# A state space scan on one core: u, projection and residual at other steps, gated products and statistics behind a product

## The chip, the cores and the metric

The kernel runs on one core of a Trainium2 chip. A core has five engines with a queue each: PE (matmul), DVE (vector), ACT (scalar functions), POOL (general) and SP, which here only starts transfers. They are synchronised by semaphores. The metric is the device time of one execution in microseconds. The kernel before takes 3232.26 us, the median of three runs (3231.24 to 3233.75).

## The reference

64 sequences of 750 x 64 numbers become 250 tokens of 128 features, then pass two Mamba layers (one forward, one on the reversed sequence), two norms and a residual. The last layer of the reference adds a one-hot pattern whose target columns lie outside of the 128 features, so it leaves only h plus its norm. Cut to what matters:

```python
h = tok(x)                                   # (64, 250, 128)
z = layernorm(h)
def mamba(x):
    xi, z_ = split(x @ in_proj.T)            # 256 inner features each
    xc = silu(conv(xi))                      # 4 taps
    dt, Bm, Cm = split(xc @ x_proj.T)        # rank 8, 16 states, 16 states
    delta = softplus(dt @ dt_w.T + dt_b)
    # per feature and state, over 250 steps:
    s = exp(delta * A) * s + delta * Bm * xc
    y = sum_n(s * Cm) + xc * Dv
    return (y * silu(z_)) @ out_proj.T
q = layernorm((mamba_f(z) + flip(mamba_b(flip(z)))) * 0.5 + z) * g + b
h = h + q
out = h + layernorm(h)
```

## The kernel before

The 64 sequences are taken two at a time: 32 chunks of 500 columns. Each chunk has two phases, the forward direction (even, d = 0) and the backward one (odd, d = 1), so there are 64 phases, and a pair of phases is a chunk. A phase has 16 units, numbered k in the phase and n over the program. A unit scans two of the 16 states of one half of the 256 features, a tile of 128 x 1000.

What a unit passes through: ACT makes the decays (`decay`, L726, three units ahead); PE fills g with B (`fill_g`); for half of the units (k = 0 to 3, 6, 7, 10, 11) the fill is B alone, and DVE multiplies it by u (`times_b`, L963, "product" below); for the others, with the pair r in TURNED, ACT has made w = u B (`make_w`, L670) and PE transposes it into g. DVE scans (`scan`, L976), POOL multiplies by C (`times_c`, L874), and PE adds the states up (`add_up`, three units later). g has two tiles: the fill of unit n + 1 waits for the scan of n - 1. There are five tiles of decays and five of states.

Around the units the next phase is prepared, each part at a step of the table of constants at L42 to L48: conv at k = 0 to 3, gates at 4 (PE matmuls L390, which need the banks that ACT's silus free), x_proj, dt and softplus at 5 to 7, the splits of B into bf16 parts on POOL at 7 and 8 (L837, L843), u (POOL, L851), its transposes (PE, `turn_u`) and their copies (ACT, L657), y back to features at 8 and 9, and the gated product y x gate (DVE, `gated`, L989) at 10 and 11 with the phase before. Once in a pair: the turn of the next chunk's z, the projection of the chunk before in two parts (`out_proj`, L450; ACT copies the halves, L688), then add z (POOL), norm q, residual (POOL, three operations), norm of the output, store. Each norm is statistics and aggregates on DVE (`statistics`), `power` on POOL (four or five operations on 125 x 4), and four activations on ACT.

All of these orders are written out: each engine runs the same loop over m and k, and in a step does what the table puts there, in the order of its own code. A step (d, k) is of a pair. PE does the fill first, then the table's parts, then the add-up; POOL first `times_c(n - 1)`, then the table's parts. Two PSUM banks (`m_ps`) serve all of the small parts in turn, in the order of the table; a part waits until the part two before it has been read.

Of the kernel before, what the change touches and what calls it, by code (L numbers as in the profile page):

```python
# [16 lines left out]
NCH = SEQS // SC  # L17
# [23 lines left out]

CONV, GATES, XPROJ, DT, SOFTPLUS, BT, Y0, Y1, U0, U1, UT0, UT1, PARTS, GATED0, GATED1 = 0, 4, 5, 6, 7, 6, 8, 9, 9, 10, 12, 13, 7, 10, 11  # L42
YT = (2, 3)

TURN, TAIL0, TAIL1, TOKENS = (0, 11), (0, 13), (0, 15), (1, 15)
STATS_Z, POW_Z, NORM_Z = (0, 1), (0, 3), (0, 7)
ADD_Z, STATS_Q, POW_Q, NORM_Q = (1, 6), (1, 7), (1, 8), (1, 9)
RESIDUAL, STATS_OUT, POW_OUT, NORM_OUT, STORE = (1, 10), (1, 12), (1, 13), (1, 15), (1, 15)  # L48

# [86 lines left out]
def audio_tower_kernel(nc, x_t, tok_w, tok_b, dirs, ln_g, ln_b, eye, eye3, minus_eye, out):  # L136


    with ExitStack() as ctx:  # L139
# [673 lines left out]
        def _(pool):  # L813
# [66 lines left out]

            def residual(c):

                if c == 0:
                    pool.wait_ge(loaded[1], LOADED[1])
                pool.wait_ge(q_ready, c + 1)
                pool.tensor_tensor(s[:], s[:], spread(lng), ALU.mult).then_inc(h1_step, 1)
                pool.wait_ge(h1_step, 2 * c + 1)
                pool.tensor_tensor(s[:], s[:], spread(lnb), ALU.add).then_inc(h1_step, 1)
                pool.wait_ge(h1_step, 2 * c + 2)
                pool.tensor_tensor(s[:], s[:], h0[c % 3][:], ALU.add).then_inc(h1_ready, 1)  # L890
# [10 lines left out]
            for m in range(PHASES):  # L901
                i, d = divmod(m, 2)
                front = m + 1 < PHASES
                for k in range(UNITS):
# [34 lines left out]
        def _(dve):  # L939
# [73 lines left out]
            for m in range(PHASES):  # L1013
                i, d = divmod(m, 2)
                for k in range(UNITS):
                    n = UNITS * m + k
                    if m > 0 and k in (GATED0, GATED1):
                        gated(m - 1, 0 if k == GATED0 else 1)
                    if (k // 2) not in TURNED:
                        times_b(n)  # L1020
                    scan(n)
                    if n == 1:
                        negate_second()
                    if i + 1 < NCH and (d, k) == STATS_Z:
                        wait_drained(dve, "tokens", i + 1, 0)
                        dve.wait_ge(z_ready, i + 1)
                        statistics(0, h0[(i + 1) % 3], i + 1)
                    if i > 0 and (d, k) == STATS_Q:
                        dve.wait_ge(s_ready, i)
                        if i > 1:  # L1030
                            dve.wait_ge(q_ready, i - 1)
                        statistics(1, s, i - 1)
                    if i > 0 and (d, k) == STATS_OUT:
                        dve.wait_ge(h1_ready, i)
                        if i > 1:
                            dve.wait_ge(out_ready, i - 1)
# [96 lines left out]
```

## Time and profile before

| | |
|---|---|
| profiled execution, whole | 3230.57 us |
| its span, first to last instruction | 3228.5 us |
| busy PE, DVE, ACT, POOL | 2932.0, 3015.3, 2999.4, 2935.3 us |
| mean granted clock of PE | 0.964 |
| scans (L976) | 1024, 2225 ns each |
| products with C (L874) | 1022, 2312 ns each |
| products with u (L963) | 512, 1188 ns each |
| gated products (L989) | 128, 651 ns each |
| u on POOL (L851) | 128, 1244 ns each |
| splits (L837, L843) | 64 each, 1015 and 1010 ns |

Four engines are busy over 90% of the span, and each for another reason. The span is 100 us of start, 31 pairs of the same length, and an end of 60 us. In a timeline a row is a run of like instructions: start, time from the first's start to the last's end, engine, line, what it writes and reads, how many, and in brackets the idle time before it with what ended that. Instructions on DVE and POOL overlap by some hundredths, so a row's start is the better ruler than its length.

### The profile page before, as it was taken

To read this page: it belongs to the slowest core of one execution; us is meant where nothing else is said; L and a number is where in the kernel's file an instruction comes from. 1 tells how busy PE (TensorE), PEld (TensorE's weight loads), DVE (VectorE), ACT (ScalarE), POOL (GpSimd) and SP (SyncE) were. 2 spreads that over 40 slices of the span, in tenths; PEclk is the share of its full clock that TensorE was granted. 3 is DMA by queue.
4 is the path that set the end of the run, shared out by engine and by line. 5 is a ranking of instruction groups with operands and counts; after the bars stand their busy time and mean duration, and the time that the engine had idled before them with its cause. 6 is when DMAs were issued, how large, how long until landed. Compare 5 with 4: busy or idle time off the path is not lost. (4 is left out here: it accounts for less than half of the span.)

```text
span 3228.5 us, 53223 instructions
## 1 busy us (share of the span) xinstructions
PE 2932.0 (91%) x18304; PEld 2233.1 (69%) x18304; DVE 3015.3 (93%) x2473; ACT 2999.4 (93%) x5626; POOL 2935.3 (91%) x1817
## 2 busy tenths in 40 slices
PE   7899999999999999999999999999999999999886
PEld 4676776776767767677677677676776776776765
DVE  5999999999999999999999999999999999999998
ACT  6999999999999999999999999999999999999995
POOL 4899999999999999999999999999999999999996
PEclk8999999999999999999999999999999999999998
DMA  3223222223222232222222222322222322222221
GB/s 90 95 78 99 92 92 92 90 86 98 93 86 91 84 99 92 92 92 82 93 92 92 92 92 78 99 92 92 92 79 97 96 95 90 87 84 99 87 88 58
DMA packets 102212, 290.52 MB, mean 90 GB/s; under 512 B 11376, under 2 KB 36155, under 8 KB 101947
## 3 DMA queue, kind: packets, MB, share of 16 engines
q1 hardware_dynamic: 101947, 287.12, 27.2%
q8 instruction: 150, 2.46, 0.3%
q14 instruction: 115, 0.94, 0.1%
HBM read 276.84 MB, written 10.24 MB: 89 GB/s over the span
## 5 line engine op out<-in xcount | busy, mean ns | idle before, releaser
L874 POOL TENSOR_TENSOR hc<-hc,c_all 128x1000 f32<-128x1000 f32 x1022 | 2343.1, 2312 | 214.3 <-DVE hc L976 213.9
L976 DVE TENSOR_TENSOR_SCAN hc<-da,g_ps 128x1000 f32<-128x1000 f32 x1024 | 2244.2, 2225 | 130.3 <-PE g_ps L348 60.3
L726 ACT ACTIVATE da<-delta,a_neg 128x498 f32<-128x498 f32 x2048 | 1331.3, 699 | 4.6 <-DVE hc L976 3.8
L348 PEld LDWEIGHTS y_ps<-ident,hc 128*125 128x125 f32 x8192 | 1049.1, 194 | 272.2 <-issue 182.4
L348 PE MATMUL y_ps<-ident,hc 128*125 128x128 f32 x8192 | 1117.6, 281 | 18.3 <-POOL hc L874 17.2
L670 ACT ACTIVATE w<-ut,bt 125x256 f32<-125x256 f32 x2048 | 891.9, 496 | 0.5 <-ACT bt L651 0.2
L348 PE MATMUL g_ps<-ident,w 125*128 125x125 f32 x4096 | 566.7, 284 | 225.3 <-DVE hc L976 214.1
L348 PEld LDWEIGHTS g_ps<-ident,w 125*128 125x128 f32 x4096 | 463.2, 146 | 272.6 <-DVE hc L976 251.4
L963 DVE TENSOR_TENSOR g_ps<-u,g_ps 128x1000 f32<-128x1000 f32 x512 | 608.4, 1188 | 39.1 <-PE g_ps L489 22.5
L381 PE MATMUL m_ps<-zt,convw 128*128 128x500 f32 x1024 | 475.8, 587 | 1.1 <-DVE a_neg L1007 1.1
L381 PEld LDWEIGHTS m_ps<-zt,convw 128*128 128x128 f32 x1024 | 189.9, 191 | 153.8 <-issue 124.1
L711 ACT ACT_TABLE_LOAD x191 | 245.1, 1283 | 3.4
L488 PE MATMUL g_ps<-dbl,pick 96*128 96x500 bf16 x512 | 199.0, 389 | 7.1 <-DVE hc L976 6.9
L489 PE MATMUL g_ps<-dbl,pick 96*128 96x500 bf16 x512 | 196.5, 384 | 0.0
L851 POOL TENSOR_TENSOR u<-delta,xc 128x500 f32<-128x500 f32 x128 | 159.2, 1244 | 0.8 <-ACT delta L643 0.8
L625 ACT ACTIVATE gate<-m_ps 128x500 f32<-128x500 f32 x128 | 75.2, 587 | 74.7 <-PE m_ps L390 74.7
L390 PE MATMUL m_ps<-zt,inw 128*128 128x500 f32 x256 | 123.0, 601 | 11.7 <-ACT xc L618 11.7
L404 PE MATMUL m_ps<-dbl,dtw 8*128 8x500 f32 x256 | 132.4, 622 | 0.1
L427 PE MATMUL m_ps<-xc,skipw 128*128 128x500 f32 x256 | 128.5, 584 | 0.0
L450 PEld LDWEIGHTS m_ps<-outw,yg 128*125 128x125 f32 x992 | 115.4, 187 | 15.1 <-ACT ut L657 10.1
L450 PE MATMUL m_ps<-outw,yg 128*125 128x128 f32 x992 | 120.5, 275 | 5.6 <-ACT ut L657 5.6
L397 PE MATMUL m_ps<-xc,xpw 128*104 128x500 f32 x256 | 117.8, 581 | 0.0
(76 smaller groups left out, 2159.5 us busy)
## 6 DMA issues: line engine op xcount, KB each, us to landing
c_all<-c_rows SPq DMA_DIRECT2D x512, 500.0 KB, 3.6
xin<-x_t SPq DMA_DIRECT2D x32, 375.0 KB, 7.5
out<-out_sb SPq DMA_DIRECT2D x31, 250.0 KB
c_rows<-dbl SPq DMA_DIRECT2D x64, 31.2 KB, 1.6
c_all<-f_conv_w SPq DMA_DIRECT2D x1, 512.0 KB
c_all<-b_conv_w SPq DMA_DIRECT2D x1, 512.0 KB
out<-out_sb SPq DMA_DIRECT2D x2, 125.0 KB
hc<-f_in_w SPq DMA_DIRECT2D x1, 128.0 KB
```

Of the source, the lines that this page charges most:

```text
L348: return pe.matmul(dst, src, ident[0:rows, 0:rows], start=first, stop=last, is_transpose=True, skip_group_check=True)
L381: mm = pe.matmul(columns(m), convw[d][:, k, db * 128:(db + 1) * 128], moving, start=k == 0, stop=k == TAPS - 1)
L450: mm = pe.matmul(m[0:TP, j * DM:(j + 1) * DM], yg[n // 2][:, n % 2, at:at + TP], outw[:, n // 2, n % 2, :], start=n == 0, stop=n == 3)
L488: pe.matmul(g[:, LEAD:BANK], pick[:, 2 * r, :], upper(dbl[p % 2][0:K2, :]), start=True, stop=True)
L489: pe.matmul(g[:, BANK:BANK + TC], pick[:, 2 * r + 1, :], upper(dbl[p % 2][0:K2, :]), start=True, stop=True).then_inc(b_filled, 1)
L670: op = act.activation(w[w_index(p, r) % WRING][:, e, j, :], ut[p % 2][:, j, :], ACT.Copy, scale=bt[p % 2][:, j, 2 * r + e:2 * r + e + 1])
L711: act.add_instruction(mybir.InstLoadActFuncSet(name=nc.get_next_instruction_name(), act_func_set_id=which, ins=[], outs=[]))
L726: op = act.activation(states(da[n % RING])[j].rearrange("p (s t) -> p s t", s=SC)[:, :, 1:T], steps, ACT.Exp, scale=a_neg[:, p % 2, db, 2 ...
L851: pool.tensor_tensor(u[p % 2][:, db, :], delta[p % 2][:, db, :], xc[p % 3][:, db, :], ALU.mult).then_inc(u_ready, 1)
L874: pool.tensor_tensor(hc, hc, c_all[:, pair % CRING].rearrange("p n t -> p (n t)"), ALU.mult).then_inc(hc_ready, 1)
L963: dve.tensor_tensor(g, u[p % 2][:, db, :].unsqueeze(1).broadcast_to([128, 2, TC]), g, ALU.mult).then_inc(dbx_ready, 1)
L976: dve.tensor_tensor_scan(h[n % HRING][:], da[n % RING][:], across(g_ps[n % 2]), 0.0, ALU.mult, ALU.add).then_inc(scanned, 1)
```

## The change

The table puts u at k = 8, 9 (from 9, 10), its transposes at 10, 11 (from 12, 13), the turn of z at 13 (from 11), the two parts of the projection at 12, 14 (from 13, 15). Norm q's steps move to the start of the odd phase: add z 0 (from 6), statistics 2, aggregates 3 (both at 7), power 4 (from 8), ACT's part 8 (from 9). The residual is cut in three functions at k = 9, 10, 11 (all at 10). The output's statistics and aggregates go to 13 (from 12), power to 14 (from 13). `statistics` is cut into `statistics` and `mean_var`. In DVE's loop the product now comes first, then the gated product, z's and q's statistics or aggregates, then the scan; the output's stay behind the scan.

```diff
-CONV, GATES, XPROJ, DT, SOFTPLUS, BT, Y0, Y1, U0, U1, UT0, UT1, PARTS, GATED0, GATED1 = 0, 4, 5, 6, 7, 6, 8, 9, 9, 10, 12, 13, 7, 10, 11
+CONV, GATES, XPROJ, DT, SOFTPLUS, BT, Y0, Y1, U0, U1, UT0, UT1, PARTS, GATED0, GATED1 = 0, 4, 5, 6, 7, 6, 8, 9, 8, 9, 10, 11, 7, 10, 11
-TURN, TAIL0, TAIL1, TOKENS = (0, 11), (0, 13), (0, 15), (1, 15)
+TURN, TAIL0, TAIL1, TOKENS = (0, 13), (0, 12), (0, 14), (1, 15)
...
-            def residual(c):
+            def residual_gain(c):
...
                 pool.wait_ge(q_ready, c + 1)
                 pool.tensor_tensor(s[:], s[:], spread(lng), ALU.mult).then_inc(h1_step, 1)
+
+            def residual_bias(c):
+
                 pool.wait_ge(h1_step, 2 * c + 1)
                 pool.tensor_tensor(s[:], s[:], spread(lnb), ALU.add).then_inc(h1_step, 1)
+
+            def residual_add(c):
+
                 pool.wait_ge(h1_step, 2 * c + 2)
                 pool.tensor_tensor(s[:], s[:], h0[c % 3][:], ALU.add).then_inc(h1_ready, 1)
...
+                    if (k // 2) not in TURNED:
+                        times_b(n)
                     if m > 0 and k in (GATED0, GATED1):
                         gated(m - 1, 0 if k == GATED0 else 1)
-                    if (k // 2) not in TURNED:
-                        times_b(n)
-                    scan(n)
-                    if n == 1:
-                        negate_second()
                     if i + 1 < NCH and (d, k) == STATS_Z:
                         wait_drained(dve, "tokens", i + 1, 0)
                         dve.wait_ge(z_ready, i + 1)
                         statistics(0, h0[(i + 1) % 3], i + 1)
+                    if i + 1 < NCH and (d, k) == MEAN_Z:
+                        mean_var(0, i + 1)
                     if i > 0 and (d, k) == STATS_Q:
...
                         statistics(1, s, i - 1)
+                    if i > 0 and (d, k) == MEAN_Q:
+                        mean_var(1, i - 1)
+                    scan(n)
+                    if n == 1:
+                        negate_second()
```

DVE in an odd phase, units 6 to 13, before (L963 is the product, L976 the scan, L989 the gated product, BN_STATS and BN_AGGR the statistics and aggregates):

```order
L963 TENSOR_TENSOR g_ps<-u,g_ps 128x1000
L976 SCALAR_TENSOR_TENSOR hc<-da,g_ps 128x1000
L949 BN_STATS stats<-s 125x6 x4
L953 BN_AGGR meanvar<-stats 125x2 x4
L976 SCALAR_TENSOR_TENSOR hc<-da,g_ps 128x1000 x2
L989 TENSOR_TENSOR yg<-gate,m_ps 128x500
L963 TENSOR_TENSOR g_ps<-u,g_ps 128x1000
L976 SCALAR_TENSOR_TENSOR hc<-da,g_ps 128x1000
L989 TENSOR_TENSOR yg<-gate,m_ps 128x500
L963 TENSOR_TENSOR g_ps<-u,g_ps 128x1000
L976 SCALAR_TENSOR_TENSOR hc<-da,g_ps 128x1000 x2
L949 BN_STATS stats<-s 125x6 x4
```

DVE in an odd phase after the change, units 7 to 13 (L976 is now the product, L989 the scan, L1002 the gated product):

```order
L976 TENSOR_TENSOR g_ps<-u,g_ps 128x1000
L989 SCALAR_TENSOR_TENSOR hc<-da,g_ps 128x1000 x3
L976 TENSOR_TENSOR g_ps<-u,g_ps 128x1000
L1002 TENSOR_TENSOR yg<-gate,m_ps 128x500
L989 SCALAR_TENSOR_TENSOR hc<-da,g_ps 128x1000
L976 TENSOR_TENSOR g_ps<-u,g_ps 128x1000
L1002 TENSOR_TENSOR yg<-gate,m_ps 128x500
L989 SCALAR_TENSOR_TENSOR hc<-da,g_ps 128x1000 x3
L959 BN_STATS stats<-s 125x6 x4
L966 BN_AGGR meanvar<-stats 125x2 x4
```

The gated products stand between product and scan, norm q's statistics are gone from here (units 2 and 3 now), and the output's come one scan later.

PE in an even phase, steps 11 to 15, before (g_ps rows are fills, y_ps rows add-ups, ident,u the transposes of u, ident,z the turn of z, L450 the projection):

```order
L348 MATMUL g_ps<-ident,w 128x125 x8
L367 MATMUL m_ps<-ident,z 128x125 x4
L348 MATMUL y_ps<-ident,hc 125x128 x8
L348 MATMUL g_ps<-ident,w 128x125 x8
L348 MATMUL m_ps<-ident,u 125x128 x4
L348 MATMUL y_ps<-ident,hc 125x128 x8
L348 MATMUL g_ps<-ident,w 128x125 x8
L348 MATMUL m_ps<-ident,u 125x128 x4
L450 MATMUL m_ps<-outw,yg 125x128 x8
L348 MATMUL y_ps<-ident,hc 125x128 x8
L348 MATMUL g_ps<-ident,w 128x125 x8
L348 MATMUL y_ps<-ident,hc 125x128 x8
```

PE in the same steps after the change, from step 11 to step 14:

```order
L348 MATMUL g_ps<-ident,w 128x125 x8
L348 MATMUL m_ps<-ident,u 125x128 x4
L348 MATMUL y_ps<-ident,hc 125x128 x8
L348 MATMUL g_ps<-ident,w 128x125 x8
L450 MATMUL m_ps<-outw,yg 125x128 x8
L348 MATMUL y_ps<-ident,hc 125x128 x8
L348 MATMUL g_ps<-ident,w 128x125 x8
L367 MATMUL m_ps<-ident,z 128x125 x4
L348 MATMUL y_ps<-ident,hc 125x128 x8
L348 MATMUL g_ps<-ident,w 128x125 x8
L450 MATMUL m_ps<-outw,yg 125x128 x8
L348 MATMUL y_ps<-ident,hc 125x128 x8
```

u's transposes are done by step 11, and a step holds one of projection, turn of z and projection.

POOL in an odd phase after the change, from the splits of step 8 to the output's norm (hc rows are products with C, u rows u, s rows the residual):

```order
L843 TENSOR_TENSOR dbl<-dbl 32x500
L851 TENSOR_TENSOR u<-delta,xc 128x500
L874 TENSOR_TENSOR hc<-hc,c_all 128x1000
L851 TENSOR_TENSOR u<-delta,xc 128x500
L886 TENSOR_TENSOR s<-s,lng 125x512
L874 TENSOR_TENSOR hc<-hc,c_all 128x1000
L891 TENSOR_TENSOR s<-s,lnb 125x512
L874 TENSOR_TENSOR hc<-hc,c_all 128x1000
L896 TENSOR_TENSOR s<-s,h 125x512
L874 TENSOR_TENSOR hc<-hc,c_all 128x1000 x3
L822 TENSOR_SCALAR minus_mean<-meanvar 125x4
```

Before, norm q's four small operations stood behind the first row, and the three rows of s together before the last three products with C; three products then lay ahead of the last row as now, but numbers 10 to 12 where it is now 11 to 13.

## Rows read from the trace of the kernel before

**Rows 1.** Windows: busy time, number of instructions; PE, PEld, DVE, ACT, POOL, clock
```profile
1485.73:1584.67 98.94, 91.10 (x575) 69.63 (x574) 93.60 (x77) 93.73 (x177) 91.98 (x57) 0.97 0.28 91
...
sum 3067.14, PE 2821.67 PEld 2154.44 DVE 2900.98 ACT 2904.33 POOL 2842.14; mean PE 91.02 PEld 69.50 DVE 93.58 ACT 93.69 POOL 91.68
```

**Rows 2.** Timeline of DVE, 1500 to 1610 us
```profile
1501.09 0.84 DVE L949 BATCH_NORM_STATS2 stats<-s 125x6 f32<-125x128 f32 x4
1501.97 0.38 DVE L953 BATCH_NORM_AGGREGATE meanvar<-stats 125x2 f32<-125x6 f32 x4
...
1506.51 0.65 DVE L989 TENSOR_TENSOR yg<-gate,m_ps 128x500 f32<-128x500 f32 x1
1507.08 1.20 DVE L963 TENSOR_TENSOR g_ps<-u,g_ps 128x1000 f32<-128x1000 f32 x1
1508.41 2.24 DVE L976 TENSOR_TENSOR_SCAN hc<-da,g_ps 128x1000 f32<-128x1000 f32 x1
...
1517.52 0.87 DVE L949 BATCH_NORM_STATS2 stats<-s 125x6 f32<-125x128 f32 x4 [0.70 <-POOL s L890]
...
1544.48 1.20 DVE L963 TENSOR_TENSOR g_ps<-u,g_ps 128x1000 f32<-128x1000 f32 x1
...
1561.66 8.62 DVE L976 TENSOR_TENSOR_SCAN hc<-da,g_ps 128x1000 f32<-128x1000 f32 x4
1572.22 2.24 DVE L976 TENSOR_TENSOR_SCAN hc<-da,g_ps 128x1000 f32<-128x1000 f32 x1 [1.94 <-PE g_ps L348]
...
1593.07 1.21 DVE L963 TENSOR_TENSOR g_ps<-u,g_ps 128x1000 f32<-128x1000 f32 x1 [0.48 <-PE g_ps L489]
```

**Rows 3.** Timeline of PE, same stretch
```profile
1510.70 1.07 PE L348 MATMUL g_ps<-ident,w 125*128 125x125 f32 x8 [1.96 <-DVE hc L976]
...
1568.38 1.98 PE L450 MATMUL m_ps<-outw,yg 128*125 128x128 f32 x16 [0.20 <-ACT ut L657]
...
1571.07 1.02 PE L348 MATMUL g_ps<-ident,w 125*128 125x125 f32 x8
...
1592.36 0.39 PE L488 MATMUL g_ps<-dbl,pick 96*128 96x500 bf16 x1
```

**Rows 4.** Timeline of POOL, same stretch
```profile
1504.67 0.24 POOL L822 TENSOR_SCALAR minus_mean<-meanvar 125x4 f32<-125x4 f32 x1
...
1506.56 2.33 POOL L874 TENSOR_TENSOR hc<-hc,c_all 128x1000 f32<-128x1000 f32 x1
...
1513.51 1.27 POOL L886 TENSOR_TENSOR s<-s,lng 125x512 f32<-125x512 f32 x1
...
1524.40 0.24 POOL L822 TENSOR_SCALAR minus_mean<-meanvar 125x4 f32<-125x4 f32 x1
...
1526.33 0.20 POOL L829 TENSOR_TENSOR shift<-minus_mean,rstd 125x4 f32<-125x4 f32 x1
1526.48 13.66 POOL L874 TENSOR_TENSOR hc<-hc,c_all 128x1000 f32<-128x1000 f32 x6
```

**Rows 5.** Timeline of ACT, same stretch
```profile
1526.88 1.64 ACT L705 ACTIVATE out_sb<-s,shift,gain 125x128 f32<-125x128 f32 x4
...
1539.99 1.25 ACT L618 ACTIVATE xc<-m_ps,convb 128x500 f32<-128x500 f32 x2
...
1565.65 0.90 ACT L670 ACTIVATE w<-ut,bt 125x256 f32<-125x256 f32 x2
...
1588.96 1.25 ACT L618 ACTIVATE xc<-m_ps,convb 128x500 f32<-128x500 f32 x2
```

**Rows 6.** Windows of PE: length, busy, granted clock, DMA share, GB/s
```profile
459.22:462.31 3.09, 3.09 (x12) 0.70 0.46 143
...
1512.00:1515.00 3.00, 1.64 (x8) 0.50 0.41 161
1515.00:1518.00 3.00, 3.00 (x16) 0.50 0.02 9
...
1561.00:1564.00 3.00, 1.32 (x13) 1.00 0.52 165
```

**Rows 7.** Timeline of DVE, 440 to 500 us
```profile
464.19 4.37 DVE L976 TENSOR_TENSOR_SCAN hc<-da,g_ps 128x1000 f32<-128x1000 f32 x2 [1.58 <-PE g_ps L348]
```

More of the change, by code:

```diff
@@ L38 @@
 BY_DVE = 2
-CONV, GATES, XPROJ, DT, SOFTPLUS, BT, Y0, Y1, U0, U1, UT0, UT1, PARTS, GATED0, GATED1 = 0, 4, 5, 6, 7, 6, 8, 9, 9, 10, 12, 13, 7, 10, 11
+CONV, GATES, XPROJ, DT, SOFTPLUS, BT, Y0, Y1, U0, U1, UT0, UT1, PARTS, GATED0, GATED1 = 0, 4, 5, 6, 7, 6, 8, 9, 8, 9, 10, 11, 7, 10, 11
 YT = (2, 3)
-TURN, TAIL0, TAIL1, TOKENS = (0, 11), (0, 13), (0, 15), (1, 15)
-STATS_Z, POW_Z, NORM_Z = (0, 1), (0, 3), (0, 7)
-ADD_Z, STATS_Q, POW_Q, NORM_Q = (1, 6), (1, 7), (1, 8), (1, 9)
-RESIDUAL, STATS_OUT, POW_OUT, NORM_OUT, STORE = (1, 10), (1, 12), (1, 13), (1, 15), (1, 15)
+TURN, TAIL0, TAIL1, TOKENS = (0, 13), (0, 12), (0, 14), (1, 15)
+STATS_Z, MEAN_Z, POW_Z, NORM_Z = (0, 1), (0, 2), (0, 3), (0, 7)
+ADD_Z, STATS_Q, MEAN_Q, POW_Q, NORM_Q = (1, 0), (1, 2), (1, 3), (1, 4), (1, 8)
+RESIDUAL, STATS_OUT, MEAN_OUT, POW_OUT, NORM_OUT, STORE = ((1, 9), (1, 10), (1, 11)), (1, 13), (1, 13), (1, 14), (1, 15), (1, 15)
 W_ACT = {2: [(-2, 4), (-1, 4)], 4: [(0, 2), (1, 2), (2, 2), (3, 2)], 6: [(6, 3), (7, 2), (8, 3)], 7: [(9, 3), (10, 3), (11, 2)]}
@@ L924, in _ @@
                             power(1, i - 1)
-                        if (d, k) == RESIDUAL:
-                            residual(i - 1)
+                        if (d, k) == RESIDUAL[0]:
+                            residual_gain(i - 1)
+                        if (d, k) == RESIDUAL[1]:
+                            residual_bias(i - 1)
+                        if (d, k) == RESIDUAL[2]:
+                            residual_add(i - 1)
                         if (d, k) == POW_OUT:
@@ L950, in statistics, with mean_var @@
                 op.then_inc(ln_step[n], 1)
+            def mean_var(n, c):
                 dve.wait_ge(ln_step[n], 2 * c + 1)
@@ L994, in _ @@
             statistics(0, h0[0], 0)
+            mean_var(0, 0)
             dve.wait_ge(loaded[0], LOADED[0])
@@ L1037, in _ @@
                         statistics(2, s, i - 1)
+                    if i > 0 and (d, k) == MEAN_OUT:
+                        mean_var(2, i - 1)
             dve.wait_ge(scanned, TOTAL)
```

## The prediction

> **What bounds the kernel now.** I read the windows of one pair of phases first, then the waits by engine, then each engine's timeline over one pair near the middle. The windows show the pattern: 31 stretches of 98.94 us with nearly the same busy time in each, DVE 93.6, ACT 93.7, POOL 92.0, PE 91.1 us [rows 1]. No engine has more than 8% of air, so the pair's length is set by a ring of waits through several engines, and the reader has to look for that ring, not for the busiest engine. A "unit" below is one scan; a phase has 16 of them, k = 0 to 15; an even phase (d = 0) and an odd phase (d = 1) make a pair.
>
> DVE shows three waits in a pair [rows 2]: 0.70 us for POOL's s before the statistics of the output, 1.94 us for PE's fill of g before scan 15 of the even phase, 0.48 us before product 6 of the odd phase. ACT never waits for DVE's scans in this stretch; it loses its time at PE, where it comes to gates, u's transposes and projections a little early. POOL is without a gap from the odd phase's unit 7 on to the end of the next even phase.
>
> The ring I find, counted from product 6 of the even phase (1544.48): DVE runs on to the odd phase; POOL takes over there, because its own work behind the scans is longer than DVE's (products with C, splits, u, three residual operations, two norms' small operations); POOL's last norm lets ACT start the output's normalisation (shift ends at 1526.33 + 0.20 = 1526.53, ACT starts at 1526.88, so only 0.35 us of slack [rows 4, 5]); ACT then has unbroken work to the end of the two silus (1539.99 + 1.25 = 1541.24, 14.36 us after 1526.88 [rows 5]); PE's gate matmuls wait for the silus, and the next fill of g stands behind them in PE's order. Where ACT is the late one, product 6 starts 1593.07 - (1588.96 + 1.25) = 2.86 us after the silus' end [rows 2, 5].
>
> **The change part by part.**
>
> *Gated products between product and scan.* Product to scan is 1.33 us (1507.08 to 1508.41) although the product lasts 1.20; an instruction that waits for nothing starts 0.08 us before the end of the one in front (four scans of 2.24 us take 8.62, so 2.155 each) [rows 2]. So the wait on the product's completion costs 1.33 - 1.12 = 0.21 us, and the gated product (0.57 from start to next start) now fills it. A unit with a gated product goes from 4.05 to 1.12 + 0.57 + 2.155 = 3.84 us, four times a pair: 0.84 us. The Trainium skill's page "VectorE: DVE Perf Modes", section "The DRAIN you can't avoid", has it that a chain of Vector instructions with a semaphore after each takes as long as one without. By that rule this term would be nothing; the trace's 1.33 against 1.12 disagrees, and that case is a rival below.
>
> *Statistics.* Before, the norms of z and q each cost 0.88 + 0.30 us between two scans, with a bubble after each of the two products beside them [rows 2]. Now the stats lie behind one product and the aggregates behind the next: units of 1.12 + 0.8 + 2.155 = 4.07 and 1.12 + 0.3 + 2.155 = 3.57. Against 2 x 3.48 + 1.18 that is 0.5 us saved for z and 0.5 for q. The output's statistics only move one unit later and keep their 1.18 us.
>
> *Residual.* POOL's three operations stood together at k = 10 behind product with C number 9 (1513.51 on [rows 4]), and DVE waited 0.70 us for the last. Now they lie one behind each of numbers 8, 9, 10, and the statistics come after scan 13. POOL ends the last one 28.3 us after scan 3 of the odd phase by the sum below, and DVE asks at about 28: I take 0.2 us of wait left, bounds 0 and 0.7.
>
> *u, its transposes and the projection on PE.* The even phase had u's second transpose and the first projection in one step. By PE rows, projection and add-up take 1571.07 - 1568.38 = 2.69 us, a fill reaches the scan 1572.22 - 1571.07 = 1.15 us after it starts and, where it is the short one, the product 0.71 us after (1592.36 to 1593.07) [rows 2, 3]. The new order from the end of scan 11 (time 0): fill 13 at 0.1, projection and add-up to 3.7, fill 14, so scan 14 at 4.9 where DVE was ready at 4.3; fill, transposes of z, add-up to 5.9, fill 15, scan 15 at 7.06 against 7.05; fill, projection, add-up to 9.5, product 16 at 10.2 against 9.2. Together 1.6 us in place of 1.94. The price is a new wait: u's transposes at k = 10 and 11 need the y bank which the gated product of the same unit frees, so PE stands about 1.4 and 0.8 us there, with an add-up and then a fill queued behind. Neither is late: the fill needs the scan's end, which comes after. ACT makes two copies of u ahead of the w of pair 7 and drops the copy of z, 0.47 us later in balance; that w ended at 1565.65 + 0.90 = 1566.55 [rows 5], so 3.7 us after scan 11 by the new count: just when fill 14 asks. Bounds for the stall: 1.0 to 2.5.
>
> *POOL's norms.* The norm of q moves ahead (k = 8 to 4), the output's norm moves behind one more product with C (k = 13 to 14). Nothing is taken off POOL. From the end of scan 3 of the odd phase POOL has [rows 4]: 11 products with C at 13.66 / 6 = 2.27 (numbers 3 to 13) 25.0, norm q 1506.56 - 1504.67 = 1.9, two splits of 1.0 and two u of 1.2 (by their means in the table of the profile), three residual operations of 1.2, the last norm 1526.53 - 1524.40 = 2.1, and 0.3 to start and to reach ACT: 37.3 us. None of it waits for DVE, whose scans are ahead all along (scan 7 ends at 11.3, POOL comes to it at 12.1). ACT would arrive at about 35.8 and now stands 1.5 us, with the whole next phase's exponentials, w and silus queued behind.
>
> **The sum.** DVE from product 6 (even) to the end of scan 3 (odd): units 6, 7 6.96; 8, 9 4.31; 10, 11 7.68; 12 to 15 8.62 + 1.6; 0, 1 6.96; 2 and 3 4.07 + 3.57: 43.8. POOL 37.3. ACT 14.36. To the next product 2.86. Ring: 98.3, and I take 98.2 since overlaps of 0.05 at the three hand-overs are counted whole. That is 0.7 us less than 98.94, for 31 pairs [rows 1]: 22 us. Against the profiled execution's 3230.57 us (span 3228.5): 3208.5. The median of the runs shown is 1.7 above that execution: **3210**.
>
> DVE alone would need 98.94 - 0.84 - 1.0 - 0.5 - 0.34 - 0.48 = 95.8, so most of what DVE saves is expected to turn up as a wait at product 6 and as ACT's wait for POOL's last norm.
>
> **Rivals.**
>
> *A: the ring through POOL isn't closed.* If POOL's last norm reaches ACT when ACT comes (35.8 instead of 37.3), the pair falls by 1.5 more to 96.7: 31 x 2.2 = 68 us, 3164. For it: DVE's saving alone is 3.1 us. Against it: POOL's durations hardly vary and its order is fixed.
>
> *B: laying work behind a product gains nothing.* The DVE part of the ring holds two gated units and q's two, 4 x 0.21 and a little: 0.9 us back, ring 99.1, 31 x 0.16 = 5 us over before, 3237. Against it: the 0.21 us stands at every product of the timeline.
>
> *C: the clock, the slower side.* In odd phases PE's granted clock is 0.50, the lower of its two levels, for at least the 6 us from 1512 to 1518, after PE had stood idle 1.96 us for a scan's end; it is 1.00 in the even phase's like place [rows 3, 6]. In the odd phase the slow stretch makes nobody late. The clock also fell at 459 us, with PE busy on small matmuls, and there DVE waited 1.58 us [rows 6, 7]. Now both phases have the same broken idle in units 10 and 11. If the clock falls there in the even phase, the two projections run at 1.2 GHz: 6 us at half speed leave 3 us of work undone, all of it on DVE's path, since PE already is the late one there. The change loses from about one pair in four (0.7 / 3.0); at half the pairs it is +0.8 us a pair, 3257, at all of them +2.3, 3303. For it: PE's work is scattered over units 10 and 11. Against it: the longest gap becomes the 1.4 us before u's transposes, and two pieces of work that lay at 12 and 13 now fill 10 and 11.
>
> *D: the moves change nothing* that the ring sees, 3232.
>
> **How the numbers follow.** Forecast 0.48 (own range 3191 to 3224: the stall's bounds are -0.6 us, 19 us down, and +0.9, of which I count half, 14 us, since w would have to be late as well), A 0.20, B 0.12, C 0.14, D 0.06. What a measurement can tell from no change is 0.2%, 6.5 us. Faster: 0.43 of the forecast's 0.48, and A: 0.63. Same: 0.04 of the forecast, D, 0.08 of B: 0.18. Slower: C, 0.04 of B, 0.01 of the forecast: 0.19. The range reaches into A on one side and most of the way to C's half case on the other: 3158 to 3248.
>
> **What would show it.** Right: pairs of about 98.2 us; product to scan without the 0.13 us gap where a gated product lies between; DVE's wait for s down to 0.2; ACT's wait for POOL's shift before the output's normalisation at 1.5 us in every pair; DVE waits of 1 to 2 us before the even phase's product 6 and of 0.6 and 1.0 before scan 14 and product 0. Wrong: no wait of ACT for shift (A), unchanged length of the units with a gated product (B), granted clock of 0.50 in the even phase's units 11 to 14 (C).

## The result and the profile after

The kernel after takes 3266.69 us (median of four runs, 3265.22 to 3272.43) against 3231.75 us for the one before in the same measurement (3230.05 to 3233.75): ratio 1.0113, 95% interval 1.01 to 1.0125. It is slower by 35 us, 1.1%. The forecast was 3210 with 3158 to 3248 around it: a gain was forecast, and a loss came.

The head of the page of after: the span, then busy time, share and instructions of each engine.

```profile
span 3266.0 us, 53223 instructions
PE 2951.0 (90%) x18304; PEld 2217.6 (68%) x18304; DVE 2993.9 (92%) x2473; ACT 2993.9 (92%) x5626; POOL 2935.0 (90%) x1817
```

DVE is busy 21 us less than before: where an instruction no longer waits for the one in front, the two overlap by some hundredths. ACT is busy 5.5 us less, POOL has what it had; PE is busy 19 us more with the same matmuls, and yet its mean granted clock is higher, 0.972 against 0.964. Both totals leave open where in the program the clock is low; the windows show it.

The windows of three pairs of phases that follow each other, taken from the start of norm q's activations on ACT to the next such start (columns as in [rows 1]: length, then busy time of PE, PEld, DVE, ACT, POOL, then PE's granted clock, DMA share and GB/s):

```profile
1421.49:1523.10 101.61, 92.66 (x575) 69.50 (x573) 93.05 (x77) 93.65 (x177) 91.95 (x58) 0.97 0.29 89
1523.10:1623.15 100.05, 91.12 (x562) 68.55 (x560) 91.44 (x75) 93.57 (x177) 91.89 (x58) 0.97 0.29 90
1623.15:1721.58 98.43, 91.35 (x587) 68.64 (x586) 94.40 (x79) 93.51 (x178) 91.93 (x58) 1.00 0.28 92
```

Before, the pairs repeated at 98.94 [rows 1]. After, there are three lengths, 98.4, 100.05 and 101.6, and they differ by 1.6 us each. The clock column names what they differ in: the pair of 98.43 has a clock of 1.00 throughout. In windows of 2 us the pair of 100.05 has one stretch at the lower clock of 0.50 (1.2 GHz) that matters, and the pair of 101.6 has two; "a fall" below is the start of such a stretch. One lies 33 to 35 us behind the pair's start, at step 4 of the even phase (gates); the other 41 to 45 us behind it, at steps 6 to 9 (projection of dt, transposes of B). In the 29 pairs from 218.26 to 3130.26 there are 21 of the first kind and 15 of the second; five pairs have neither. (2912.0 - 29 x 98.39) / 36 = 1.6 us for each.

The account against before: 29 pairs at a mean of 100.41, against 99.01 before over the same number, are 41 us more; start and end together are 3 us less; the spans differ by 37.5 us.

The waits of after (engine, tile, line, what ended the wait: us in total, times, longest):

```profile
ACT out_sb L705 <- POOL shift L829: 73.2, 31, 13.5
PE m_ps L390 <- ACT xc L618: 55.3, 31, 3.2
DVE g_ps L976 <- PE g_ps L489: 136.9, 110, 5.2
DVE stats L959 <- POOL s L896: 17.2, 25, 1.0
```

The same four of before:

```profile
ACT out_sb L705 <- POOL shift L829: 13.5, 5, 10.3
PE m_ps L390 <- ACT xc L618: 11.7, 33, 3.9
DVE g_ps L963 <- PE g_ps L489: 22.5, 33, 6.6
DVE stats L949 <- POOL s L890: 20.6, 30, 0.7
```

The first three rise together and are one chain: ACT stands for POOL's last norm in every pair, PE's gate matmuls then stand for ACT's silus, and DVE's product stands for the fill behind the gates. In the pair from 1523.10, two rows of ACT, three of PE and one of DVE (start, length, engine, line, tile, count, and in brackets the idle time before and what ended it):

```profile
1542.98 1.65 ACT L705 ACTIVATE out_sb<-s,shift,gain 125x128 f32<-125x128 f32 x4 [2.01 <-POOL shift L829]
1556.11 1.24 ACT L618 ACTIVATE xc<-m_ps,convb 128x500 f32<-128x500 f32 x2
...
1553.91 1.07 PE L348 MATMUL g_ps<-ident,w 125*128 125x125 f32 x8
1556.84 2.71 PE L390 MATMUL m_ps<-zt,inw 128*128 128x500 f32 x4 [1.86 <-ACT xc L618]
...
1561.06 0.50 PE L488 MATMUL g_ps<-dbl,pick 96*128 96x500 bf16 x1
...
1561.89 1.20 DVE L976 TENSOR_TENSOR g_ps<-u,g_ps 128x1000 f32<-128x1000 f32 x1 [3.78 <-PE g_ps L489]
```

The same place in the pair without a fall:

```profile
1643.07 1.65 ACT L705 ACTIVATE out_sb<-s,shift,gain 125x128 f32<-125x128 f32 x4 [1.74 <-POOL shift L829]
1656.20 1.25 ACT L618 ACTIVATE xc<-m_ps,convb 128x500 f32<-128x500 f32 x2
...
1654.83 1.07 PE L348 MATMUL g_ps<-ident,w 125*128 125x125 f32 x8
1656.93 1.96 PE L390 MATMUL m_ps<-zt,inw 128*128 128x500 f32 x4 [1.03 <-ACT xc L618]
...
1659.60 0.39 PE L488 MATMUL g_ps<-dbl,pick 96*128 96x500 bf16 x1
...
1660.31 1.20 DVE L976 TENSOR_TENSOR g_ps<-u,g_ps 128x1000 f32<-128x1000 f32 x1 [1.29 <-PE g_ps L489]
```

From the start of the gates to the start of the fill, the same twelve matmuls take 1561.06 - 1556.84 = 4.22 us in the one and 1659.60 - 1656.93 = 2.67 us in the other: 1.55 us, near the 1.6 us between the pairs. Windows of PE over the two places (length, busy time, granted clock):

```profile
1555.00:1557.00 2.00, 0.16 (x1) 1.00 0.02 8
1557.00:1559.00 2.00, 2.00 (x4) 0.72 0.00 0
1559.00:1561.00 2.00, 2.00 (x9) 0.50 0.72 214
...
1657.00:1659.00 2.00, 2.00 (x7) 1.00 0.00 0
```

PE stands 1.86 us, starts, and is soon at half speed. Before, PE came to the gates without a wait:

```profile
1541.19 1.86 PE L390 MATMUL m_ps<-zt,inw 128*128 128x500 f32 x4
```

Before had low stretches too, around units 11 to 13 of nearly every odd phase [rows 6]. They made nobody late: most last 6.8 us and three only 3.4, and the pairs with either take 98.9. After has none there. That is how the mean clock could rise while the kernel became slower: the falls moved from a place with slack to places on the ring.

### The profile page after: what moved, and what is told of

It is laid out like the page before. It is cut to its first block, busy times and chain, and to the rows that moved or that the text cites. A ratio compares the mean times of both kernels' runs of the same rounds, so it can differ in the third digit from the quotient of the medians.

```text
span 3266.0 us, 53223 instructions
## 1 busy us (share of the span) xinstructions
PE 2951.0 (90%) x18304; PEld 2217.6 (68%) x18304; DVE 2993.9 (92%) x2473; ACT 2993.9 (92%) x5626; POOL 2935.0 (90%) x1817
## 4 chain that ended last, share of the span: by engine, by line
DVE 29%; PE 24%; ACT 21%; issue 16%; POOL 10%; DVEq 0%; DMA 0%; POOLq 0%; ACTq 0%; SPq 0%
DVE hc L989 20%; DVE g_ps L976 9%; ACT da L726 8%; POOL hc L874 7%; PE y_ps L348 6%; PE g_ps L348 5%; ACT w L670 5%; PE m_ps L390 4%; PE m_ps L450 3%; PE m_ps L381 2%; ACT L711 2%; ACT L618 1%; ACT out_sb L705 1%; POOL rstd L825 1%; ACT yts L680 1%
## 5 line engine op out<-in xcount | busy, mean ns | idle before, releaser
L989 DVE TENSOR_TENSOR_SCAN hc<-da,g_ps 128x1000 f32<-128x1000 f32 x1024 | 2243.4, 2224 | 78.5 <-PE g_ps L348 33.2
L976 DVE TENSOR_TENSOR g_ps<-u,g_ps 128x1000 f32<-128x1000 f32 x512 | 608.9, 1189 | 152.8 <-PE g_ps L489 136.9
L348 PE MATMUL g_ps<-ident,w 125*128 125x125 f32 x4096 | 558.3, 281 | 134.6 <-DVE hc L989 91.5
L390 PE MATMUL m_ps<-zt,inw 128*128 128x500 f32 x256 | 147.5, 703 | 55.3 <-ACT xc L618 55.3
L348 PE MATMUL m_ps<-ident,u 128*125 128x128 f32 x512 | 82.4, 283 | 43.9 <-DVE yg L1002 42.8
L450 PE MATMUL m_ps<-outw,yg 128*125 128x128 f32 x992 | 118.6, 273 | 0.0
L705 ACT ACTIVATE out_sb<-s,shift,gain 125x128 f32<-125x128 f32 x124 | 51.1, 482 | 73.2 <-POOL shift L829 73.2
```

The lines of the kernel that those rows point to most:

```text
L348: return pe.matmul(dst, src, ident[0:rows, 0:rows], start=first, stop=last, is_transpose=True, skip_group_check=True)
L390: pe.matmul(columns(m), inw[d][:, db * 128:(db + 1) * 128], moving, start=True, stop=True).then_inc(job_filled, 1)
L450: mm = pe.matmul(m[0:TP, j * DM:(j + 1) * DM], yg[n // 2][:, n % 2, at:at + TP], outw[:, n // 2, n % 2, :], start=n == 0, stop=n == 3)
L976: dve.tensor_tensor(g, u[p % 2][:, db, :].unsqueeze(1).broadcast_to([128, 2, TC]), g, ALU.mult).then_inc(dbx_ready, 1)
L989: dve.tensor_tensor_scan(h[n % HRING][:], da[n % RING][:], across(g_ps[n % 2]), 0.0, ALU.mult, ALU.add).then_inc(scanned, 1)
```

## The experiments

Two theories stood at the start. **Theory 1**: POOL's last norm, one product with C too late, holds ACT; ACT holds PE at the gates; PE's clock falls behind that wait, and the fall, not the wait, makes the loss. **Theory 2**: the new order of u, turn and projection on PE loses the time. The later runs ask how long the ring is without the falls. The kernel before was measured again beside each group of runs: 3231.34, 3232.18 and 3231.65 us; each ratio is against those.

### POOL's last norm one product earlier

```diff
-RESIDUAL, STATS_OUT, MEAN_OUT, POW_OUT, NORM_OUT, STORE = ((1, 9), (1, 10), (1, 11)), (1, 13), (1, 13), (1, 14), (1, 15), (1, 15)
+RESIDUAL, STATS_OUT, MEAN_OUT, POW_OUT, NORM_OUT, STORE = ((1, 9), (1, 10), (1, 11)), (1, 13), (1, 13), (1, 13), (1, 15), (1, 15)
```

> The changed kernel with one number moved: POOL's norm of the output at step 13 of the odd phase again, behind product with C number 12 and not 13; all else as after. Theory 1 (ring plus clock): in the changed kernel ACT stands 2.0 us a pair for POOL's last norm, comes late to the next even phase's silus, PE stands 1.9 us for them at its gate matmuls, its granted clock falls in that gap in most pairs, and DVE waits up to 3.8 us at product 6. With the norm 2.3 us earlier ACT's wait before the output's normalisation is under 0.4 us, PE's gap before the gates under 0.6 us, the falls at step 4 go, a pair takes 96.7 to 97.6 us and the kernel 3165 to 3200 us. Theory 2 (the loss is in PE's new steps for u and the projection): 3255 to 3270, no better than the changed kernel.

Measured: 3163.17 us (3162.36 to 3165.04), ratio 0.979 (0.9776 to 0.9805). One number in the table is worth 103 us; the time is just under the 3165 to 3200 expected of theory 1. Windows of a pair without and of one with a fall, and ACT's wait:

```profile
1379.28:1475.62 96.34, 89.39 (x575) 67.15 (x573) 92.84 (x77) 93.34 (x177) 91.69 (x58) 1.00 0.30 93
1475.62:1573.50 97.88, 90.92 (x575) 68.78 (x573) 93.11 (x77) 93.47 (x177) 91.87 (x58) 0.98 0.30 92
...
ACT out_sb L705 <- POOL shift L829: 10.6, 2, 10.4
```

ACT's wait is gone but for the first pair, no fall is left at the gates, and a fall at steps 6 to 9 is left in 6 of 29 pairs. So the placement of POOL's last norm makes the loss, and it also hides a gain of 2% that the rest of the change brings. Of the 103 us, 29 x (98.39 - 96.34) = 59 are the clean pair (without a fall at either place), and most of the other 44 are falls that no longer come; whether the falls come of the wait is for the next run.

### The wait kept, the fall taken away

PE does one fill twice, in the even phases' unit 5, before it reports the fill done. That is more work for PE, put into the gap ahead of the gates. The wait that is kept is ACT's for POOL; PE's own stand becomes shorter by the second fill.

```diff
-                    for e in range(2):
+                    for e in 2 * [0, 1] if k == 5 and p % 2 == 0 and p > 0 else [0, 1]:
```

> The changed kernel with PE doing one fill of g twice in each even phase: the one for unit 5, just ahead of the gate matmuls, with the same data, before it is reported. That is 0.9 us more work for PE in a place where it stands for ACT's silus, and nothing else. Theory 1: the work keeps the clock at its upper level there; the pair goes from a mean of 100.4 to near the 98.4 us that pairs without a fall take; 3205 to 3235 us. ACT's wait for POOL's norm stays near 2 us. Theory 2 (the clock is a sign of the wait and costs nothing itself): 3264 to 3295, since PE has more work.

Measured: 3228.31 us (3226.33 to 3229.07), ratio 0.9989 (0.9979 to 0.9998), 38 us less than after. One pair of it, PE's rows at the gates, and ACT's wait:

```profile
1209.16:1307.59 98.43, 90.30 (x583) 68.11 (x581) 92.94 (x77) 93.39 (x177) 91.93 (x58) 1.00 0.28 91
...
1240.01 1.92 PE L348 MATMUL g_ps<-ident,w 125*128 125x125 f32 x16
1242.94 1.96 PE L390 MATMUL m_ps<-zt,inw 128*128 128x500 f32 x4 [1.01 <-ACT xc L618]
...
ACT out_sb L705 <- POOL shift L829: 73.0, 31, 11.8
```

ACT still waits 73.0 us for POOL, and the clean pairs are as long as after's clean pairs, but all falls at the gates are gone, and 21 falls at 1.6 us are 34 of the 38 us. This parts the two: ACT's wait alone gives pairs of 98.4 us, a little under before; the low clock gives the loss. (At steps 6 to 9 there are 11 falls in 29 pairs, where after has 15.) Adding work to the engine whose clock falls made the kernel faster.

### Which part of the change carries it

Three runs split the change. In the first, after's code with before's table: only the laying of gated products and statistics behind a product is left.

```diff
-CONV, GATES, XPROJ, DT, SOFTPLUS, BT, Y0, Y1, U0, U1, UT0, UT1, PARTS, GATED0, GATED1 = 0, 4, 5, 6, 7, 6, 8, 9, 8, 9, 10, 11, 7, 10, 11
+CONV, GATES, XPROJ, DT, SOFTPLUS, BT, Y0, Y1, U0, U1, UT0, UT1, PARTS, GATED0, GATED1 = 0, 4, 5, 6, 7, 6, 8, 9, 9, 10, 12, 13, 7, 10, 11
-TURN, TAIL0, TAIL1, TOKENS = (0, 13), (0, 12), (0, 14), (1, 15)
+TURN, TAIL0, TAIL1, TOKENS = (0, 11), (0, 13), (0, 15), (1, 15)
-ADD_Z, STATS_Q, MEAN_Q, POW_Q, NORM_Q = (1, 0), (1, 2), (1, 3), (1, 4), (1, 8)
-RESIDUAL, STATS_OUT, MEAN_OUT, POW_OUT, NORM_OUT, STORE = ((1, 9), (1, 10), (1, 11)), (1, 13), (1, 13), (1, 14), (1, 15), (1, 15)
+ADD_Z, STATS_Q, MEAN_Q, POW_Q, NORM_Q = (1, 6), (1, 7), (1, 7), (1, 8), (1, 9)
+RESIDUAL, STATS_OUT, MEAN_OUT, POW_OUT, NORM_OUT, STORE = ((1, 10), (1, 10), (1, 10)), (1, 12), (1, 12), (1, 13), (1, 15), (1, 15)
```

> The changed program text with the step table of the kernel before: the gated products, z's and q's statistics stand between product and scan (q's statistics and aggregates both in unit 7), but u, its transposes, the projection, the residual and all norms are at their old steps. Theory 1: DVE gains 0.84 us for the gated products and 0.2 to 0.5 for each of z's and q's statistics, of which the ring through POOL and ACT lets 0.4 to 0.8 us a pair through; the clock falls only in the odd phase as before and costs nothing: 3205 to 3222 us. If laying work behind a product gains nothing: 3230 to 3234.

Measured: 3253.74 us (3251.93 to 3255.81), ratio 1.007 (1.0055 to 1.0085), a miss for every theory. DVE and POOL around unit 7 of an odd phase:

```profile
1607.47 0.86 DVE L959 BATCH_NORM_STATS2 stats<-s 125x6 f32<-125x128 f32 x4
...
1608.67 4.34 DVE L989 TENSOR_TENSOR_SCAN hc<-da,g_ps 128x1000 f32<-128x1000 f32 x2
...
1611.02 2.31 POOL L874 TENSOR_TENSOR hc<-hc,c_all 128x1000 f32<-128x1000 f32 x1 [1.13 <-DVE hc L989]
...
DVE stats L959 <- POOL s L896: 62.2, 30, 2.4
```

With before's steps the statistics of q come ahead of the scan of unit 7, and that scan is the one at which POOL takes over the ring. It starts 1.2 us later, POOL stands 1.13 us and has unbroken work from there on, and DVE gets s later: 2.1 us of wait in each pair instead of 0.7. Most pairs without a fall at steps 4 to 9 take 99.4 us, 0.5 more than before. Work that was put ahead of a scan to save time on DVE delays here the engine that takes the scan; this is read from the rows, and no run moved these statistics alone.

The second keeps the new norms and the new code, and takes the steps of u, its transposes, turn and projection back: the first four lines of that diff (CONV ... and TURN ...) and nothing else.

```diff
-TURN, TAIL0, TAIL1, TOKENS = (0, 13), (0, 12), (0, 14), (1, 15)
+TURN, TAIL0, TAIL1, TOKENS = (0, 11), (0, 13), (0, 15), (1, 15)
```

> The changed kernel with the steps of u, its transposes, the turn of z and the projection as before; norms and residual at their new steps. Theory 1: POOL's last norm is as late as in the changed kernel, so ACT's wait for it is 1.5 to 2.5 us, PE stands for the silus and its clock falls at step 4 in many pairs: 3255 to 3285 us. Theory 2 (PE's new steps lose the time): 3205 to 3225.

Measured: 3265.02 us (3262.9 to 3267.2), ratio 1.0104 (1.0087 to 1.0121), the same as after. The two waits of the chain are there in full:

```profile
ACT out_sb L705 <- POOL shift L829: 81.0, 31, 13.6
PE m_ps L390 <- ACT xc L618: 55.7, 32, 3.2
```

So the new steps on PE don't lose the time: theory 2 falls. The equal totals hide two differences, though. A pair without a fall:

```profile
1722.58:1821.95 99.37, 89.04 (x575) 67.32 (x573) 92.81 (x77) 93.61 (x177) 91.89 (x58) 1.00 0.28 90
```

The clean pair is 1.0 us longer than after's and 0.4 longer than before's, so with the old steps ACT's wait costs something without any fall; and falls at the gates come in 10 of 29 pairs and not in 21. The new steps save 1.0 us in a clean pair here too, and more falls take it back. What they are worth shows with POOL out of the way. The third run is the same edit on top of the first experiment's kernel (old steps of u, turn and projection, last norm at 13):

> The version with POOL's last norm at step 13, with the old steps of u, its transposes, the turn of z and the projection. Against that version (3163 us) it shows what the new steps on PE are worth when POOL holds nobody. Theory 1 (ACT is the bound then, with 93.7 us of work a pair and only waits for PE at gates and projection; the old steps add the stall of 1.94 us and ACT's waits for u's transposes): pairs of 97 to 98 us, 3180 to 3215. If PE's steps don't matter: 3160 to 3170.

Measured: 3192.08 us (3191.59 to 3194.06), ratio 0.9876 (0.9862 to 0.9889), with 24 of 29 pairs at 97.3 to 97.8 and five at 98.5 to 99.1. Against 3163.17, the new steps save 29 us.

### What laying the gated product behind the product is worth

The kernel before, with two statements of DVE's loop exchanged:

```diff
+                    if (k // 2) not in TURNED:
+                        times_b(n)
                     if m > 0 and k in (GATED0, GATED1):
                         gated(m - 1, 0 if k == GATED0 else 1)
-                    if (k // 2) not in TURNED:
-                        times_b(n)
```

> The kernel before with one edit: the gated product stands behind the product with u and ahead of the scan; table, norms and statistics as before. Theory 1 (each of the four units loses the 0.21 us gap; two of them lie on the ring through POOL and ACT; the clock falls in odd phases as before and costs nothing): pairs of 98.4 to 98.7 us, 3215 to 3226 us. If the time of the pair is set elsewhere or the falls of the clock move to where they cost: 3228 to 3245.

Measured: 3229.26 us (3228.84 to 3233.09), ratio 0.9993 (0.9984 to 1.0002): no change where 6 to 17 us were expected. The pair stays at 98.95. PE's and DVE's rows at scan 15 of the even phase, and DVE's at the odd phase's second gated unit, show where the saving goes:

```profile
1506.18 1.21 DVE L963 TENSOR_TENSOR g_ps<-u,g_ps 128x1000 f32<-128x1000 f32 x1 [0.33 <-PE g_ps L489]
...
1565.85 1.04 PE L348 MATMUL g_ps<-ident,w 125*128 125x125 f32 x8 [0.77 <-ACT w L670]
...
1571.38 2.24 DVE L976 TENSOR_TENSOR_SCAN hc<-da,g_ps 128x1000 f32<-128x1000 f32 x1 [2.12 <-PE g_ps L348]
```

DVE reaches scan 15 earlier and waits there longer (2.12, it was 1.94 [rows 2]), since PE's fill waits 0.77 us for ACT's w. Product 6 starts at 1543.64 here and at 1544.48 before, so from product 6 to scan 15 are 27.74 us in both: what is saved in between lies beside PE and ACT. In the odd phase the product, which no longer has the gated product ahead of it, comes 0.33 us too early for its fill, so most of the 0.42 us is a wait again. By the rows, then, the ring of before has PE and ACT in it where DVE was made faster; that is read, not tested by an edit.

The same exchange together with the new steps of u, turn and projection:

> As the kernel before with the gated product behind the product, and with the new steps of u, its transposes, the turn of z and the projection; norms, residual and statistics as before. Theory 1: the even phase's stall at the projection falls from 1.94 to about 1.4 us and the odd phase's clock fall goes; the output's norm on POOL is as early as before, so ACT doesn't stand for it: 3195 to 3220 us. If the new steps are what costs in the changed kernel: 3240 to 3265.

Measured: 3229.57 us (3228.38 to 3233.53), ratio 0.999 (0.9981 to 0.9999), no change again, another miss. Now DVE stands 1.2 us a pair for POOL's block of three residual operations, and ACT 1.8 us for PE's tokens (L358), which it copies:

```profile
DVE stats L949 <- POOL s L890: 35.5, 30, 1.4
ACT h L592 <- PE m_ps L358: 56.4, 32, 7.2
```

Neither part gains alone; each runs into the next engine. Pairs without a costly fall are at 98.2 to 99.0, those with a fall at steps 6 to 9 at 100.0.

### What bounds the ring once the last norm is early

All on top of the first experiment's kernel, or of after. First, on the first experiment's kernel, ACT's copy of the projection's second half one step later, since ACT comes to it before PE has the half ready:

```diff
-                    if i > 0 and (d, k) == TAIL1:
+                    if i > 0 and (d, k) == (0, 15):
```

> The version with POOL's last norm at step 13, and ACT copies the second half of the projection one step later (15, not 14), so that it doesn't stand 0.85 us a pair for it. Theory 1 (ACT is the bound of that version: its waits of 0.70 + 0.26 + 0.85 + 0.69 + 0.26 = 2.76 us and 93.6 us of work make its pair of 96.34): 0.3 to 0.8 us a pair less, 3138 to 3155 us. If DVE or POOL is the bound there: 3160 to 3166.

Measured: 3168.09 us (3166.22 to 3171.84), ratio 0.9802 (0.9788 to 0.9815). A miss: the clean pair is 96.35, not changed. This wait of ACT alone was not the bound; that the kernel is 5 us slower goes with falls at steps 6 to 9 in 11 pairs and not in 6. The next to suspect in the first experiment's kernel is DVE's wait for s: in the pair from 1379.28 it is 0.70 us ahead of the statistics at 1390.07.

The next run takes that one away. Norm q's steps go one unit ahead, so that DVE does its statistics in units 1 and 2 and POOL's busy stretch starts sooner:

```diff
-ADD_Z, STATS_Q, MEAN_Q, POW_Q, NORM_Q = (1, 0), (1, 2), (1, 3), (1, 4), (1, 8)
+ADD_Z, STATS_Q, MEAN_Q, POW_Q, NORM_Q = (1, 0), (1, 1), (1, 2), (1, 3), (1, 8)
```

On top of after, without the first experiment's edit:

> The changed kernel with q's statistics, aggregates and POOL's norm of q one step earlier each (odd phase 1, 2, 3, not 2, 3, 4); POOL's last norm stays at step 14. POOL stands idle for DVE at these early steps and from product with C number 3 on it never does, so the 1.9 us of norm q leave the busy stretch. Theory 1 (pairs without a clock fall are set by that stretch, through ACT's wait for POOL's last norm): clean pairs of 97.4 to 97.8 us in place of 98.39, falls at step 4 of the even phase as before; 3225 to 3250 us. If POOL isn't what sets the clean pairs: 98.3 to 98.5 us, 3260 to 3270.

Measured: 3240.42 us (3234.14 to 3247.23), ratio 1.0027 (1.0016 to 1.0037), 26 us less than after. The clean pair is 97.90, just over the 97.4 to 97.8 expected; ACT's wait is 56.1 us in total instead of 73.2. Falls at the gates remain, in 11 of 29 pairs, and at steps 6 to 9 in 14; about half of the 26 us are the clean pair, the rest is that after has 21 and 15:

```profile
1209.82:1307.72 97.90, 91.08 (x587) 68.62 (x586) 94.39 (x79) 93.52 (x178) 91.99 (x58) 1.00 0.29 92
```

On top of the first experiment's kernel:

> The version with POOL's last norm at step 13 (3163 us, clean pairs 96.34), with norm q one step earlier. There DVE waits 0.70 us a pair for POOL's last residual operation, 28.3 us after scan 3, and the rest of the pair is DVE's. Theory 1 (this ring of DVE and POOL binds that version, which is why ACT's wait for the projection could be taken away for nothing): the wait for s goes, clean pairs of 95.4 to 96.0, 3135 to 3155 us. If ACT binds it: 3160 to 3166.

Measured: 3162.57 us (3159.67 to 3166.15), ratio 0.9783 (0.9767 to 0.98): the same as without it, a miss (3135 to 3155 expected). DVE's wait for s fell as foreseen, but the clean pair only from 96.34 to 96.27, for a new wait stands at the even phase's product 6:

```profile
1298.43 0.87 DVE L959 BATCH_NORM_STATS2 stats<-s 125x6 f32<-125x128 f32 x4 [0.18 <-POOL s L896]
1323.15 1.20 DVE L976 TENSOR_TENSOR g_ps<-u,g_ps 128x1000 f32<-128x1000 f32 x1 [0.50 <-PE g_ps L489]
```

So taking DVE's wait for s away is worth 0.07 us. The reading is that two rings of nearly the same length lie beside each other, one through POOL's s and one through ACT. It is tested by both edits at once, the norm of q one unit ahead and ACT's copy at step 15:

> As the one before, with ACT's copy of the second half of the projection at step 15. Theory 1: once POOL no longer binds, ACT does, and now its 0.85 us wait for the projection counts: clean pairs of 94.9 to 95.7, 3120 to 3145 us and faster than the one before by 5 us or more. If DVE with PE's stall binds: the same as the one before.

Measured: 3151.73 us (3149.74 to 3154.6), ratio 0.9753 (0.9738 to 0.9767). This is the fastest kernel of the study, 80 us under before and 115 under after.

```profile
1185.11:1281.21 96.10, 89.40 (x575) 67.17 (x573) 92.85 (x77) 93.28 (x177) 91.80 (x58) 1.00 0.29 94
```

The pair is 96.10, so the direction was right and the size (94.9 to 95.7) was not: ACT, put off at one place, comes to PE too early at the next, and its wait for PE's transposes of y (L680) grows from 9.7 to 32.6 us in total. Of the 11 us against the kernel with only norm q moved, 29 x 0.17 = 5 are the clean pair, 3.5 lie ahead of the first pair (which starts at 219.87 and not at 223.38), and the rest are one fall fewer at steps 6 to 9 (five, not six) and one pair fewer that is 0.9 us longer behind a fall late in the pair before.

## Why the prediction was wrong

**The ring: right in mechanism and in size, where the clock stays up.** The ring was forecast at 98.2 us, and a pair without a fall takes 98.37 to 98.43. Its terms hold one by one. From product 6 at 1561.89 to the next, at 1660.31, with scans 3 and 4 of the odd phase and the rows of the pair without a fall shown above:

```profile
1603.30 4.33 DVE L989 TENSOR_TENSOR_SCAN hc<-da,g_ps 128x1000 f32<-128x1000 f32 x2
```

DVE to the end of scan 3: 1603.30 + 2.155 - 1561.89 = 43.57 us, forecast 43.8. POOL until ACT starts: 1643.07 - 1605.46 = 37.61, forecast 37.3. ACT until the silus' end: 1656.20 + 1.25 - 1643.07 = 14.38, forecast 14.36. To the next product 6: 1660.31 - 1657.45 = 2.86, forecast 2.86. ACT's wait for POOL was put at 1.5 us and is 1.74 in the clean pair (2.01 in the other). Statistics and aggregates of q behind a product make units of 4.00 and 3.53 us, forecast 4.07 and 3.57.

**The gated products: right on the size, right on what it is worth only together with the rest.** Product to gated product to scan, and the next product:

```profile
1521.19 1.21 DVE L976 TENSOR_TENSOR g_ps<-u,g_ps 128x1000 f32<-128x1000 f32 x1
1522.31 0.67 DVE L1002 TENSOR_TENSOR yg<-gate,m_ps 128x500 f32<-128x500 f32 x1
1522.89 2.23 DVE L989 TENSOR_TENSOR_SCAN hc<-da,g_ps 128x1000 f32<-128x1000 f32 x1
```

1.12 + 0.58 + 2.155 = 3.85 us for the unit, forecast 3.84; the 1.33 us from product to scan of before [rows 2] are 1.12 to an independent instruction that follows. So rival B falls as a mechanism. The Trainium skill's page "VectorE: DVE Perf Modes", section "The DRAIN you can't avoid", says that a semaphore behind each instruction of a chain costs nothing extra; this trace disagrees, with 1.33 us where the scan waits for the product and 1.12 where the next instruction doesn't. Done alone the exchange gained nothing. The forecast has the even phase's two gated units on the ring (the 7.68 of its sum) and the odd phase's off it; in the kernel before, the even phase's 0.42 us were lost again by scan 15, and the pair stayed at 98.95.

**The stall before scans 14 to 16 of the even phase: nearly right.** Forecast 0.6 and 1.0 us at scan 14 and product 0, together 1.6. After:

```profile
1585.77 4.39 DVE L989 TENSOR_TENSOR_SCAN hc<-da,g_ps 128x1000 f32<-128x1000 f32 x2 [0.63 <-ACT da L726]
1590.96 1.20 DVE L976 TENSOR_TENSOR g_ps<-u,g_ps 128x1000 f32<-128x1000 f32 x1 [0.80 <-PE g_ps L489]
```

Together 1.4, though the first comes from ACT's decays and not from PE's fill. PE's stand for the y bank before u's transposes, put at 1.4 and 0.8 us, is 0.69 at k = 10 and none at k = 11.

**DVE's wait for s: wrong in size, without weight.** It was to fall to 0.2 us and stayed at 0.7 (17.2 us in 25 waits). In after ACT's ring is the longer one, so it costs nothing there; with the last norm early it bound the pair by no more than 0.07 us, as the run with norm q one step earlier showed.

**The step that failed: the sum itself, and rival C's place.** "ACT 14.36. To the next product 2.86. Ring: 98.3" takes PE's part from the silus' end to the next product at full clock in every pair. With a fall at the gates that term is 1561.89 - (1556.11 + 1.24) = 4.54 us. The same sum says that ACT now stands 1.5 us for POOL with the silus queued behind; PE has to stand for the silus, and the forecast never asked what PE's clock does after that. It asked this only for units 11 to 14 of the even phase (rival C), with "the longest gap becomes the 1.4 us before u's transposes" as the argument against; the longest gap of the even phase became the 1.86 us at the gates. In units 11 to 14 nothing fell. C's size was off too: it counted 6 us at half speed for a fall, and the falls here last 3.4 us and cost 1.6. In place of 29 x 98.2 came 29 x 98.4 + 36 x 1.6 = 2912 us: 6 us come from the ring's length and 58 from the clock, with 21 falls at the gates and 15 at steps 6 to 9. The runs bear out the first kind apart from the wait: ACT's wait without falls at the gates (fill done twice) gives 3228, with them 3267.

**Rival A** had the mechanism and the number of another kernel: POOL's last norm in time, pair 96.7, 3164. With the norm one step earlier came 96.34 and 3163. A needed no luck with durations but one entry of the table, and after does not have that entry.

**What stays open.** Which stands make the clock fall. Of the 29 pairs of after, PE stands 1.8 to 1.9 us at the gates in 24, and the clock falls there in 21 of them; in the other five it stands 1.0 us, and it falls in none. The silus end at the same place of the pair in both kinds. What differs is PE's fill of unit 5, which starts 1654.83 - 1623.15 = 31.68 us behind the start of the pair without a fall and 1553.91 - 1523.10 = 30.81 behind that of the other, and each of the five pairs follows one with a low stretch some 93 us behind its start, late in the odd phase. So a fall that costs its own pair nothing goes with a later fill and with no fall at the next gates; the rows don't show more of the cause. The length of the stand does not decide alone. With the old steps of u and projection 20 pairs have the same stand of 1.8 to 1.9 us and 10 of them the fall, with norm q one step earlier it is 23 and 11; and in after PE stands nearly as long in the odd phase, with no fall behind it:

```profile
1532.64 1.04 PE L348 MATMUL g_ps<-ident,w 125*128 125x125 f32 x8 [1.69 <-ACT w L670]
```

The falls at steps 6 to 9, 15 in after and still 6 in the first experiment's kernel, have no wait of PE over 0.3 us in the 5 us ahead of them. They begin within 1.4 us of the end of the small matmuls with 8 and 16 rows, as the one near 460 us of before did [rows 6], and slow the add-up and the fill behind those; most pairs have the same small matmuls and no fall, and no run changed them. The fastest kernel still has five of these falls, 8 us.

## What to carry to other kernels

When a sum over a ring of waits says that an engine will stand somewhere new, ask what each engine behind it does during the stand, down to the clock of PE: here ACT's wait of 1.7 to 2.0 us was affordable, and the low clock behind it cost 1.6 us in 21 of 29 pairs, which is the whole loss. Put the small operation that releases another engine one place early rather than one place late in a full queue: one step of POOL's last norm moved this kernel by 3.2%. And a saving on an engine with 92% of the span busy can be worth nothing until another ring of nearly the same length is shortened too: the exchange of product and gated product gained nothing alone, so test parts of such a change apart and together.

## What the hardware showed that I had not expected

The mean granted clock is no measure of what the clock costs: it rose from 0.964 to 0.972 while the kernel lost 35 us, because the low stretches moved from units 11 to 13 of the odd phase, where they were free, to the gates and to steps 6 to 9 of the even one. The granted clock has to be read at the places on the ring. And eight matmuls of useless work in 31 pairs, put into PE's gap, took 38 us off the kernel (3266.69 to 3228.31) although PE had more to do. The Trainium skill's page "TensorE: Matmul & The Clock Gate", section "HAM oscillation — how this bites in real kernels", warns that idle gaps between groups of matmuls bring PE back to its low clock. The gates of after agree (0.50 behind 21 of 24 stands of 1.8 to 1.9 us, 1.00 behind the five of 1.0), while the falls at steps 6 to 9 came with PE busy.
